# A GNN message-passing kernel: row sums of the edge stage in PSUM instead of SBUF

## What was changed

The row sums `xsum` (17 for each partition, of the pieces of x in the loop) and `msum` (4, of the messages) are written to and read from a bank of PSUM, `ps[2][:, 1, :]`, that the edge stage leaves unused. The last, longer piece of x keeps `xsum` in SBUF. `msum` is no longer carved from the arena, so that what is carved after it lies 16 bytes lower in each partition.

```diff
--- before.py
+++ after.py
@@ -160,7 +160,6 @@
         agg = [carve3(C, S) for _ in range(ARING)]
         wj_a, wb_a = carve(C), carve(C)
         cnt, moved, adapt, z2 = carve(C), carve(C), carve(C), carve(C)
-        msum = carve3(C, 1)
         xsum = carve3(2 * CJ, 1)
         srcf, trash, cw, zcol = carve(NT), carve(NT), carve(NT), carve(NT)
         zdiff = carve3(ZK, ZW, BF16)
@@ -204,6 +203,8 @@
         p_type, p_hid = ps[0][:, 0, :], ps[0][:, 1, :]
         p_gate, p_pair = ps[1][:, 0, :], ps[1][:, 1, :]
         p_agg = ps[2][:, 0, :]
+        p_xs = ps[2][:, 1, 0:CJ].rearrange("p (j k) -> p j k", k=1)
+        p_ms = ps[2][:, 1, 32:32 + C].rearrange("p (j k) -> p j k", k=1)
         p_look = [ps[3][:, n, :] for n in range(2)]
         p_z = ps
         p_gam = ps[ZRING][:, 0, 64:64 + H].rearrange("p (j k) -> p j k", j=1)
@@ -727,7 +728,7 @@
                 if piece:
                     lo = (c - (PEEL - 1)) * CJ
                     dve.wait_ge(s_xp[f % RING], (c // RING) * 16)
-                    V.reduce_sum(xsum[:, 0:CJ, :], xc[:, bass.ds(lo, CJ), :], axis=AX_X).then_inc(s_xs, 1)
+                    V.reduce_sum(p_xs, xc[:, bass.ds(lo, CJ), :], axis=AX_X).then_inc(s_xs, 1)
                 compare(c, f, 1)
                 dve.wait_ge(s_mask, c + 1)
                 V.scalar_tensor_tensor(moved[:, :], cnt[:, :], 1.5, trash[:, bass.ds(c * C, C)],
@@ -743,13 +744,13 @@
                     dve.wait_ge(s_ag, c)
                 V.tensor_copy(rhs[:, :, H], tg[w][:, :, H])
                 dve.wait_ge(s_m1, c + 1)
-                V.reduce_sum(msum[:, :, :], msg[:, :, :], axis=AX_X).then_inc(s_m2, 1)
+                V.reduce_sum(p_ms, msg[:, :, :], axis=AX_X).then_inc(s_m2, 1)
                 if piece:
                     dve.wait_ge(s_xs, c - (PEEL - 2))
-                    V.scalar_tensor_tensor(xc[:, bass.ds(lo, CJ), :], xsum[:, 0:CJ, :].broadcast_to([P, CJ, H]), -1.0 / H,
+                    V.scalar_tensor_tensor(xc[:, bass.ds(lo, CJ), :], p_xs.broadcast_to([P, CJ, H]), -1.0 / H,
                                            xc[:, bass.ds(lo, CJ), :], ALU.mult, ALU.add).then_inc(s_xd, 1)
                 dve.wait_ge(s_m2, c + 1)
-                V.scalar_tensor_tensor(rhs[:, :, 0:H], msum[:, :, :].broadcast_to([P, C, H]), -1.0 / H,
+                V.scalar_tensor_tensor(rhs[:, :, 0:H], p_ms.broadcast_to([P, C, H]), -1.0 / H,
                                        msg[:, :, :], ALU.mult, ALU.add).then_inc(s_msg, 1)
 
             partner(0, 0)
```

## The computation

```python
gate = silu(edge_attr @ W1.T + b1) @ W2.T + b2
gate = gate + sum(emb[z[src]] * (emb[z[dst]] @ adaptW.T), -1)
cw = where(distances < 6.0, 0.5 * (cos(pi * distances / 6.0) + 1.0), 0.0)
mj = node_mult[dst]
msg = gate * h[dst] * (cw * mj)[:, None]
agg = segment_sum(msg, src) / clip(segment_sum(mj, src), 1e-8)[:, None]
y = h + agg                       # h is x
y = (y - mean(y)) / sqrt(var(y) + eps) * gamma + beta
out = layernorm(x + y)
```

## Where the time went without the edit

| | before |
|---|---|
| time, median of 3 runs | 898.4 us (898.3 to 900.92) |
| the profiled execution's own time | 901.18 us |
| its span | 899.3 us |
| GpSimd busy (POOL) | 734.5 us, 82% |
| TensorE busy (PE) | 648.1 us, 72% |
| VectorE busy (DVE) | 614.2 us, 68% |
| ScalarE busy (ACT) | 473.2 us, 53% |
| chain that ended last | POOL 40%, issue 19%, DMA 16%, DVE 9%, ACT 9% |
| mean granted TensorE clock | 0.749 |

### Profiler output for the unedited kernel

The page is one execution under the profiler, slowest core; times in us unless marked ns, Lnnn a source line. Parts: engine busy times, 40 slices in busy tenths (PEclk is TensorE's granted clock), DMA queues, the critical chain, the costliest instruction groups (busy, mean ns, idle before and its releaser), DMA issues.

```text
span 899.3 us, 13477 instructions
## 1 busy us (share of the span) xinstructions
PE 648.1 (72%) x3490; PEld 507.0 (56%) x3490; DVE 614.2 (68%) x2083; ACT 473.2 (53%) x1332; POOL 734.5 (82%) x551
## 2 busy tenths in 40 slices
PE   0667767767777768667784875787149999999996
PEld 0557657656676757556674765677024444444443
DVE  5565866666666667666563654567069999999994
ACT  0536544444444444444452533342028888888887
POOL 7777888888888888888888878785589999999992
PEclk9877876676666676776656555566559999999999
DMA  7996444444444444444444343422344454545422
GB/s 246 419 398 165 87 84 86 84 85 84 64 81 76 84 85 84 84 85 85 76 67 74 58 76 50 101 17 12 57 123 157 165 178 161 186 155 184 166 96 111
DMA packets 76097, 106.47 MB, mean 118 GB/s; under 512 B 36979, under 2 KB 55939, under 8 KB 74243
## 3 DMA queue, kind: packets, MB, share of 16 engines
q1 hardware_dynamic: 40416, 94.75, 31.5%
q0 software_dynamic: 34496, 9.96, 15.3%
q10 hardware_dynamic: 1122, 1.04, 0.4%
HBM read 61.92 MB, written 43.79 MB: 118 GB/s over the span
## 4 chain that ended last, share of the span: by engine, by line
POOL 40%; issue 19%; DMA 16%; DVE 9%; ACT 9%; PE 4%; SPq 2%; ACTq 1%; DVEq 0%; POOLq 0%
POOL sums L444 29%; DMA sums<-arena 11%; POOL arena L430 9%; DVE ss L798 8%; DMA sums<-xc 4%; ACT arena L567 4%; ACT arena L588 2%; ACT arena L593 2%; SPq L323 2%; PE ps L946 1%; PE ps L951 1%; PE ps L941 1%; DMA bet<-in_beta 1%; DMA arena<-sums 1%; POOL arena L462 0%
## 5 line engine op out<-in xcount | busy, mean ns | idle before, releaser
L444 POOL DMA_INDIRECT sums<-arena x196 | 311.3, 1588 | 70.8 <-issue 58.4
L430 POOL DMA_INDIRECT arena<-in_table,arena x196 | 197.2, 1006 | 59.6 <-issue 52.3
L892 PE MATMUL ps<-arena 128*128 128x196 bf16 x784 | 129.8, 355 | 97.8 <-ACT arena L502 97.3
L905 PEld LDWEIGHTS ps<-arena 128*128 128x128 f32 x980 | 172.6, 267 | 11.9 <-DVE arena L752 3.3
L892 PEld LDWEIGHTS ps<-arena 128*128 128x128 bf16 x784 | 108.4, 143 | 111.9 <-ACT arena L502 104.4
L905 PE MATMUL ps<-arena 128*128 128x49 f32 x980 | 166.0, 343 | 3.1 <-DVE arena L752 3.1
L502 ACT ACTIVATE arena<-arena 128x512 bf16<-128x512 int32 x196 | 129.7, 711 | 24.1 <-DMA arena<-in_attr 12.6
L567 ACT ACTIVATE arena<-ps,rs 128x48 f32<-128x48 f32 x552 | 116.2, 339 | 0.1
L509 ACT ACTIVATE arena<-ps,arena 128x512 bf16<-128x512 f32 x49 | 33.6, 686 | 154.9 <-PE ps L850 154.9
L698 DVE SCALAR_TENSOR_TENSOR arena<-arena 128x128 f32<-128x128 int32 x196 | 100.1, 548 | 0.0
L681 DVE SCALAR_TENSOR_TENSOR ps<-arena,ps 128x196 f32<-128x196 f32 x196 | 75.1, 424 | 35.0 <-PE ps L892 35.0
(11 more groups left out here) (107 smaller groups left out, 1094.2 us busy)
## 6 DMA issues: line engine op xcount, KB each, us to landing
sums<-xc SPq DMA_DIRECT2D x14, 1372.0 KB, 22.8
out<-arena SPq DMA_DIRECT2D x45, 408.0 KB, 2.6
xc<-in_x SPq DMA_DIRECT2D x44, 408.0 KB, 4.5
arena<-in_src_row SPq DMA_DIRECT2D x49, 256.0 KB, 3.2
arena<-sums SPq DMA_DIRECT2D x45, 220.5 KB, 2.9
arena<-sums SPq DMA_DIRECT2D x45, 196.0 KB, 2.8
arena<-in_attr SPq DMA_DIRECT2D x49, 80.0 KB, 3.9
arena<-in_table,arena POOLq DMA_INDIRECT x196, 4.2
```

Source lines behind the costliest of these rows:

```text
L430: pool.indirect_dma_start(tg[r][:, t, :], None, table, bass.IndirectOffsetOnAxis(ap=cols[:, g:g + 1], axis=0)).then_inc(s_tg[r], 16)
L444: pool.indirect_dma_start(sums, bass.IndirectOffsetOnAxis(ap=idx[r][:, t:t + 1], axis=0), agg[q][:, t, :], None, compute_op=ALU.add).then_ ...
L892: last = mm(p_look[g][:, b * ZW:(b + 1) * ZW], above[f % 2][:, k, t * P:(t + 1) * P], zdiff[:, k, :], start=(k == 0), stop=(k == ZK - 1))
L905: last = mm(p_agg[:, k * S:(k + 1) * S], mk[:, o:o + P], rhs[:, t, :], start=(t == k), stop=(t == C - 1))
```

## Forecast, written ahead of the run

The prediction took GpSimd's gathers and scatters, issue gaps and scatter landings to bound the edge stage, with VectorE outside that chain. It summed 898.4 + 0 and forecast 898.5 us, range 896.0 to 900.8.

## Timing with the edit

Run time stayed within half a per cent, down by 0.37%.

| | before | after |
|---|---|---|
| median of 12 runs | 898.35 us (896.15 to 901.8) | 894.76 us (893.62 to 897.01) |
| ratio | | 0.9963, 95% interval 0.995 to 0.9975 |
| profiled execution's own time, span | 901.18, 899.3 us | 894.18, 892.3 us |
| first scatter starts, last one starts | 68.8, 643.9 us | 69.2, 638.2 us |
| gathers issued between first and last scatter: number, busy | 148, 150.3 us | 148, 144.8 us |

The medians differ by 3.6 us, and the ratio of 0.9963 says 0.37%. Of these 7.0 us, 6.0 lie between the first and the end of the last scatter.

What follows compares the result with a forecast made beforehand.

Steps and rivals of the forecast that it cites:

- the four instructions: VectorE's reduction and subtraction of x and the same two of the messages, 0 to 0.74 us in a chunk as upper bound.
- VectorE's idle time of 2.6 to 3.8 us in a chunk: VectorE's wait before index line L741, 2.63 and 3.83 us in two neighbouring chunks, said to keep added time off the chain.
- The gather at 411.60 us: Gather beside the x subtraction after L741, 0.98 us, set against 1.02 us at 408.98 us beside an idle VectorE.

## Looking back

### Why the prediction was wrong

The prediction was 898.5 us, no change, with a range of 896.0 to 900.8; measured were 894.76 us against 898.35, a ratio of 0.9963 (0.995 to 0.9975).

The main cause of the gain is that the subtraction of the mean from x, a VectorE instruction of 1.0 us in 44 of 49 chunks, no longer holds up the indirect DMAs that GpSimd issues while it runs. With the row sums in SBUF, 39 gathers and scatters that began under it took 7.2 us more in all than the shortest of their kind (0.940 and 1.542 us); with the sums in PSUM, 39 that began under it took 0.4 us more. GpSimd's issues are the chain of that stage, so this comes through. With the row sums of x alone in PSUM the kernel took 895.88 us (ratio 0.9974, 0.996 to 0.9989); with those of the messages alone 898.82 us (1.0002, 0.9991 to 1.0014). Another instruction shows the same: with the row sums left in SBUF and only the triangle of ones that the mask compares read put in PSUM, the kernel took 896.97 us (0.9973, 0.9963 to 0.9984).

- That GpSimd's issues and the landing of scatters bound the edge stage, and that VectorE is not in that chain: right. From 100 to 560 us the chain after is still scatters 47.6%, issue 21.8%, gathers 16.5% and landings 14.2%.
- That the four instructions themselves would be 0 to 186 ns longer each and hidden in idle time: nearly right. The reduction of x went from 997 to 1004 ns, the subtraction stayed at 997, and the two of the messages moved by less than 10 ns. That VectorE's idle time of 2.6 to 3.8 us in a chunk makes VectorE's work free was wrong beyond that: the subtraction done in two halves, both with sums in PSUM, added 1.0 us of work to a chunk and cost 6.4 us in all (901.19 against 894.76 us), as mask compares came to lie over the start of scatters (excess of the issues under them 11.5 instead of 5.7 us). With the triangle of ones that the mask compares read in PSUM too, the same two halves, there with sums in SBUF, fell from 905.01 to 899.64 us.
- The step that failed was the one that set a gain aside: that a gather beside the subtraction of x took 0.98 us and one beside an idle VectorE 1.02 us, so that VectorE's reads don't hold up GpSimd. The gather at 411.60 us began when the subtraction, from 410.76 us on, had only 0.16 us to run, so that nearly nothing could be held. And the two gathers have different places in their chunk. After the change the first, second and third gather following the scatters took 1.02, 0.98 and 0.94 us in a chunk with none of them held; the gather that the prediction read, at 0.98 us, is a third, so it was in fact 0.04 us late, and it was compared with a first. In the same trace the gather at 434.49 us, 0.18 us after the subtraction began, took 1.64 us. The longest duration of each group (1639 ns for gathers with a median of 981, 2122 for scatters with 1563) would have led to it.

  The subtraction beside the row that was read, and the pair that was missed, in the kernel before; then three gathers in a row of the kernel after:

```profile
410.76 0.99 DVE L749 SCALAR_TENSOR_TENSOR xc<-arena,xc 128x816 f32<-128x816 f32 x1
...
434.31 1.00 DVE L749 SCALAR_TENSOR_TENSOR xc<-arena,xc 128x816 f32<-128x816 f32 x1
...
434.49 1.64 POOL L430 DMA_INDIRECT arena<-in_table,arena  x1 [0.30 <-ACT arena L538]
```

```profile
99.81 1.02 POOL L431 DMA_INDIRECT arena<-in_table,arena  x1 [0.30 <-issue]
101.13 0.98 POOL L431 DMA_INDIRECT arena<-in_table,arena  x1 [0.30 <-DMA sums<-arena]
102.42 0.94 POOL L431 DMA_INDIRECT arena<-in_table,arena  x1 [0.30 <-issue]
```

- The chance of 0.10 for a gain of over 0.3% rested on that one row.

The Trainium skill, page "SBUF — State Buffer", section "SBUF: two separate sides", says that VectorE and GpSimd share one pair of SBUF ports under an exclusive lock, and that a VectorE operation "with two SBUF inputs" takes it against a GpSimd operation that reads SBUF. By that rule the subtraction, with one operand moved to PSUM, lets go of the pair, and the trace agrees: 2.12 us for a scatter under it before, 1.54 us after. That section of the Trainium skill has the one of the two that begins first keep the pair and the other blocked. The traces show that for GpSimd only: in the kernel before, 39 subtractions of x that began while a gather or scatter was being issued took 0.99 to 1.00 us, and the five others 1.00 us. The same section of the Trainium skill names descriptor writing for DMAs issued by GpSimd as what is starved, with VectorE's 2-port modes as the cause; here the holding instruction is a plain float32 one of two operands (816 elements in 997 ns), and no run here shows what mode it ran in.

What stays open is the size. In the two traces 6.8 us of excess went and 1.6 us under mask compares and 1.0 us on one scatter under the subtraction of the last piece of x came, which leaves the 4.2 us by which the excess fell; gaps on GpSimd of over 0.36 us fell by another 1.8 us. The medians differ by 3.6 us. Whether the change brings about the new meetings, or they differ from one execution to the next, can't be said from one trace each. The landing isn't delayed beyond the issue: with the two halves in PSUM, the 29 scatters that took over 1.75 us landed 1.61 us (median) after their issue ended, and those that took at most 1.58 us landed 1.62 us after it.

### What to carry to other kernels

Where GpSimd's indirect DMAs are the chain, look at the longest of them, not at the mean, and at which VectorE instruction was running when it began. If that one reads two tensors from SBUF, put the small or constant one in PSUM, if a bank is free: here nothing of VectorE's work got shorter, and the time fell all the same, by 3.6 of 898 us. An engine with idle time is not free to fill, as its instructions can hold another engine that has none; and a row that is to show the absence of an effect has to be compared with one at the same place of the cycle, and with a real overlap.

### What the runs showed of the hardware

- A held issue ends a constant time after VectorE's instruction does, one for each kind of issue and place in the chunk. In the kernel before, VectorE's subtraction ended 0.56 to 0.82 us after four gathers, each the third of its chunk, had begun, and these took 0.81 or 0.82 us from its end on; a fifth, the first of its chunk, took 0.89 us. Three scatters, the fourth of their chunk, needed 1.42 us from its end on. The scatter under the 1.86 us subtraction of the last piece, in the kernel after, took 2.52 us and ended 1.42 us after it. Unheld, a third gather takes 0.94 us, a first one 1.02, and a fourth scatter 1.54 or 1.55.
- What counts is who began first, and by how much. A subtraction with both operands in SBUF that began 0.20 us after a gather didn't lengthen it (0.98 us, and its end 0.81 us after that of the half before it). Nor did mask compares just ahead of a scatter: in the kernel before, eleven scatters that began 0 to 0.08 us after a mask compare with over 0.3 us to run took 1.55 to 1.57 us. Over all traces, mask compares with both operands in SBUF held none of the issues that they led by up to 0.07 us and all that they led by 0.1 us or more with at least 0.25 us to run; in between both occur. The message subtraction did hold on a shorter lead: with only the row sums of x in PSUM, seven issues that it led by 0.01 to 0.08 us, while the subtraction of x before it was ending, were held by 0.14 to 0.21 us each. What sets the lead stays open.
- A reduction, which reads one tensor of SBUF, held nothing: in the kernel before 28 scatters began under the reduction of x, with 0.27 us of excess in all, before any of it was in PSUM.
- The effect isn't bound to one instruction: the mask compares, with int32 and float32 operands in SBUF, hold scatters as well (1.87 us under one with the two halves in PSUM), and with their triangle in PSUM the excess under them fell from 4.1 to 1.2 us and the kernel's time by 0.27% (0.9973, 0.9963 to 0.9984).
